# A two-layer graph network kernel on one core: mask in halves by batch, a split moved behind another, one copy sooner, one mask ahead of the sums

## What was changed

In pass 1, the mask is written in two instructions, one for each batch of the pair, and the neighbour products of each batch wait for their own half. The second part of pair 2's messages is written behind the aggregate's second part instead of behind the mask. `gate_hidden(1)` stands behind `ln1_apply(1)` on ScalarE instead of behind `xn_first(1)`; it moves in pass 1 alone, as all other passes take the other branches. Behind the loop, the last mask stands ahead of the sums of the last layer norm of pair 14. The core of the diff:

```diff
@@ ScalarE, loop
                 if i >= 1:
                     ln1_apply(i)
+                if i == 1:
+                    gate_hidden(i)
                 if in_parts(i):
                     mask_first(i)
...
                 elif ahead is not None:
                     xn_first(i)
-                    gate_hidden(i)
@@ VectorE
+            def mask_halves(i):
+                dve.wait_ge(adj_turned, i + 1)
+                dve.wait_ge(exp_ready, i + 1)
+                dve.wait_ge(xn_done, i)
+                for k, done in enumerate((amask_half_ready, amask_ready)):
+                    dst, factor = (tile[:].rearrange("m t (p b n) -> m t p b n", p=2, b=BP)[:, :, :, k]
+                                   for tile in (amask, adjT[i % 2]))
+                    exp = ps[:, DA:DB + 1, :].rearrange("m t (p b n) -> m t p b n", p=2, b=BP)[:, :, :, k]
+                    dve.tensor_tensor(dst, exp, factor, ALU.mult).then_inc(done, 1)
...
                 if i == 1:
                     conv_pair(1, 0)
-                    mask(i)
-                    message_second(2)
-                if i == 1:
+                    mask_halves(i)
                     v_differences(1)
...
                         xn_second(i)
                         agg_second(i)
+                    if i == 1:
+                        message_second(2)
                     if ahead is not None:
                         conv_sum(ahead, 0)
@@ VectorE, tail
+            mask(last)
             dve.wait_ge(y_turned, last)
             tail_variance(TAIL_LN1_WHOLE, WHOLE, y_tiles(last, WHOLE), 4 * LN_EPS)
-            mask(last)
@@ TensorE, neighbours
                     pe.wait_ge(msg_ready, i + 1)
-                    pe.wait_ge(amask_ready, i + 1)
+                    if i != 1:
+                        pe.wait_ge(amask_ready, i + 1)
...
+                if i == 1:
+                    pe.wait_ge(amask_half_ready, 1)
+                    batch_products(HALVES[0], GNI, whole_msg[i], amask)
+                    pe.wait_ge(amask_ready, i + 1)
+                    batch_products(HALVES[1], GNI, whole_msg[i], amask).then_inc(xn_done, 1)
+                    return
```

More of the change, by code:

```diff
@@ L310, in build_program @@
         amask_ready = sem("amask_ready")
+        amask_half_ready = sem("amask_half_ready")
         amask_split = sem("amask_split")
```

## The program it belongs to

```python
# layer 0
h = relu(bn1(conv1(xT))); h = bn2(conv2(h))            # 17 taps
x_conv = relu(h + xT)
s = x @ w_se.T + b_se
A = exp(-dist(s, s)) * mask                             # mask is adj
msg = relu(x @ w_msg.T + b_msg)
x_nmp = A @ msg
gi = concat(x_conv, x_nmp) @ w_ih.T + b_ih ; gh = x @ w_hh.T + b_hh
r = sigmoid(gi_r + gh_r); z = sigmoid(gi_z + gh_z)
n = tanh(gi_n + r * gh_n)
x = layernorm(x + (1 - z) * n + z * x)
# layer 1
h = (1 + eps) * x + adj @ x
x = layernorm(x + relu(h @ W1 + b1) @ W2 + b2)
```

## Baseline

| what | value |
|---|---|
| median of 3 runs | 403.57 us |
| time of the profiled execution | 403.19 us |
| its span | 401.1 us |
| granted TensorE clock, mean | 0.996 |
| TensorE busy | 381.1 us (95%) |
| VectorE busy | 354.4 us (88%) |
| ScalarE busy | 270.9 us (68%) |
| GpSimd busy | 192.3 us (48%) |

### Profiler output for the unedited kernel

One profiled execution on the slowest core, in us unless ns is written; L12 is line 12 of the kernel. 1 busy time (PEld: TensorE's weight loads), 2 busy tenths in 40 slices (PEclk: granted clock), 3 DMA queues, 4 the chain that ended last, 5 costly groups with the idle time before them and its releaser, 6 DMA issues.

```text
span 401.1 us, 7115 instructions
## 1 busy us (share of the span) xinstructions
PE 381.1 (95%) x2355; PEld 335.0 (84%) x2355; DVE 354.4 (88%) x743; ACT 270.9 (68%) x541; POOL 192.3 (48%) x363
## 2 busy tenths in 40 slices
PE   7899998999999999999999999999999999999884
PEld 6899876898788888898888988898889988888653
DVE  6889988899979998899979998899979997795795
ACT  2756466677776778767776778768786777757253
POOL 6362044382626636382635627282645726280624
PEclk9999999999999999999999999999999999999998
DMA  8922121120304021220303021303002020000001
GB/s 234 218 35 49 34 50 30 26 54 29 78 27 80 26 48 36 48 58 29 79 28 78 28 38 43 81 0 79 2 28 53 28 53 2 26 0 29 0 28 52
DMA packets 66441, 19.47 MB, mean 49 GB/s; under 512 B 59699, under 2 KB 66246, under 8 KB 66278
## 3 DMA queue, kind: packets, MB, share of 16 engines
q1 hardware_dynamic: 66110, 17.77, 19.0%
q10 hardware_dynamic: 168, 1.12, 0.8%
q0 software_dynamic: 128, 0.13, 0.4%
HBM read 14.82 MB, written 4.19 MB: 47 GB/s over the span
## 4 chain that ended last, share of the span: by engine, by line
DVE 43%; PE 33%; issue 11%; ACT 7%; POOL 3%; DMA 1%; SPq 1%; DVEq 0%; ACTq 0%
PE ps L1473 6%; PE ps L1475 6%; PE ps L1474 6%; PE ps L1681 5%; DVE yc L1115 4%; DVE st L1196 3%; DVE yT L1189 2%; DVE r_t L1187 2%; DVE st L1202 2%; POOL rstd L600 2%; DVE g L1064 2%; DVE r_t L1179 2%; DVE r_t L1182 2%; DVE amask L1158 2%; ACT x L839 2%
## 5 line engine op out<-in xcount | busy, mean ns | idle before, releaser
L1473 PE MATMUL ps<-v_hi,w_hi 128*128 128x256 f32 x272 | 81.1, 298 | 1.7 <-ACT ghn L805 1.0
L1474 PE MATMUL ps<-v_lo,w_hi 128*128 128x256 f32 x272 | 77.6, 285 | 0.0
L1475 PE MATMUL ps<-v_hi,w_lo 128*128 128x256 f32 x272 | 77.4, 285 | 0.0
L647 POOL TENSOR_TENSOR r_t<-xT,r_t 128x512 f32<-128x512 f32 x15 | 19.2, 1279 | 95.9 <-ACT r_t L816 95.9
L1473 PEld LDWEIGHTS ps<-v_hi,w_hi 128*128 128x128 f32 x272 | 51.3, 189 | 5.7 <-DVE v_lo L1087 1.4
L1474 PEld LDWEIGHTS ps<-v_lo,w_hi 128*128 128x128 f32 x272 | 51.4, 189 | 0.3
L1475 PEld LDWEIGHTS ps<-v_hi,w_lo 128*128 128x128 f32 x272 | 51.4, 189 | 0.0
L607 POOL TENSOR_TENSOR late<-x,b_row 128x512 f32<-128x512 f32 x14 | 18.1, 1294 | 36.0 <-DVE v_t L1053 36.0
L613 POOL TENSOR_TENSOR adjT<-adjT,diag 128x512 f32<-128x512 f32 x16 | 20.8, 1300 | 28.7 <-DVE yT L1189 28.5
L1115 DVE SCALAR_TENSOR_TENSOR yc<-m_pm,ls,yc 128x512 f32<-128x512 f32 x48 | 34.1, 751 | 0.0
L600 POOL TENSOR_TENSOR rstd<-var,minus_half 128x4 f32<-128x4 f32 x29 | 33.9, 1168 | 0.0
(11 more groups left out here) (224 smaller groups left out, 1158.0 us busy)
## 6 DMA issues: line engine op xcount, KB each, us to landing
adj_sq<-in_adj_dram SPq DMA_DIRECT2D x64, 128.0 KB, 2.8
out_dram<-late SPq DMA_DIRECT2D x15, 256.0 KB, 2.1
x_in<-in_x_dram SPq DMA_DIRECT2D x48, 64.0 KB, 2.4
late<-in_L_gnn_conv_w_dram ACTq DMA_DIRECT2D x1, 1088.0 KB, 5.6
x_in<-in_x_dram SPq DMA_DIRECT2D x4, 256.0 KB, 5.7
ih_nat<-in_L_gnn_w_ih_dram SPq DMA_DIRECT2D x1, 384.0 KB, 3.8
gin<-in_L_gnn_W_dram SPq DMA_DIRECT2D x2, 128.0 KB, 3.2
out_dram<-late SPq DMA_DIRECT2D x2, 128.0 KB, 2.0
```

What stands on the lines that cost most here:

```text
L1473: pe.matmul(dst, w_hi[:, block_, :], moving_hi, start=start, stop=False)
L1474: pe.matmul(dst, w_hi[:, block_, :], moving_lo, start=False, stop=False)
L1475: return pe.matmul(dst, w_lo[:, block_, :], moving_hi, start=False, stop=stop)
```

## Timing with the edit

About level: a run takes 0.3% less time than it did.

The changed kernel took 401.86 us (median of 12 runs, 401.49 to 403.44) against 403.3 us (median of 12 runs) for the kernel before: ratio 0.997, 95% interval 0.9958 to 0.9981, so 0.8 to 1.7 us less. The profiled executions took 401.49 and 403.19 us, with spans of 399.4 and 401.1 us. The granted clock was 0.997 and 0.996.

What follows compares the result with a forecast made beforehand. The prediction took TensorE to bound the second iteration, with two standstills. From 403.57 us it took 0.87 us for pass 1 (the first wait's 0.55 us within it) and 0.05 us for the tail: 402.7 us, range 402.2 to 403.4 us.

Steps and rivals of the forecast that it cites:

- First wait: TensorE's 1.56 us wait for the mask in pass 1; with half ready near 60.5, neighbour products start 0.55 us sooner.
- the risk that each half would cost 1.22 us: Pass 1, VectorE: differences start at 62.2, v_lo ends 0.65 us later, time about 404.2 us; slower by over 0.2%: 0.06.
- Second wait: TensorE's 0.95 us wait for ghn in pass 1; v_lo then releases point products near 65.6, 0.87 us sooner, 0.55 included.
- What pass 1 gives is kept to the end: Behind pass 1, TensorE's waits are all under 0.6 us, so the second iteration's gain should last to the end.
- The moved split of the messages costs nothing: Pass 1, VectorE: 0.6 us moves behind h_lo, where convolution gates leave room; xc_lo still ends before they begin.
- Tail, 0.05 us: Behind the loop: mask delays x1 by about 0.36 us; neighbour products start 0.7 us sooner, the aggregate only about 0.05.
- the sum, 403.57 - 0.87 - 0.05: Whole kernel: base time less the 0.87 us of pass 1 and 0.05 us of the tail, giving 402.65 us.

## Afterwards

### Why the kernel gained more than was forecast

The forecast was 402.7 us, 0.92 us below the 403.57 us that three runs of the kernel before had given; the changed kernel took 401.86 us, against 403.3 us before (twelve runs each). So 0.27 us of the miss is the base, and the gain was 1.44 us instead of 0.92 us. The main cause of the gain is the second standstill of TensorE in the second iteration: its point products for the next convolution start 0.94 us sooner after the last product ahead of the mask (6.35 instead of 7.29 us).

- **First wait, neighbour products 0.55 us sooner thanks to the mask in halves.** The size was near: the wait shrank from 1.56 to 1.06 us, as a half took about half of the whole (1.28 us for both, 1.22 us whole), so the risk that each half would cost 1.22 us did not come about. It was rightly counted inside the second wait, not on top of it. But it had no share at all in it: with the mask whole again and all else changed, the stretch took 6.28 us, even less. With the halves, TensorE only waits longer for v_lo, the second part of the next convolution's differences (0.49 us instead of nothing).
- **Second wait, point products 0.87 us sooner, set by v_lo.** The mechanism held, and nearly the size: 0.94 us (the forecast's own two starts, 66.49 and 65.6 us, differ by 0.89). The differences started 0.53 us sooner after the last product ahead of the mask, where 0.5 was forecast. It takes both edits to get all of it. With the split of the messages back in front of the differences, the stretch took 6.96 us and TensorE waited 1.11 us for v_lo. With the copy of ghn back behind that of xn_hi, it took 6.74 us and TensorE waited 0.88 us for ghn. Undone alone, the first costs 0.6 us and the second 0.4 us; against the 7.29 us before, the earlier copy alone still gives 0.33 us and the moved split alone 0.55 us. The split helps even where ghn releases, as ghn is copied behind v_hi, which the differences feed.
- **What pass 1 gives is kept to the end, as TensorE's waits behind it are all under 0.6 us.** It is kept: no later stretch loses more than 0.07 us of the lead. But one of those waits was 0.61 us, for the last whole y, and that one changed.
- **The moved split of the messages costs nothing.** It ran at 66.50 us, and xc_lo still ended (69.11 us) before the convolution gates began (70.88 us).
- **Tail, 0.05 us.** The trace shows 0.10 us: counted from the turn of the last whole y, the mask delayed x1 by 0.23 us, not by 0.36 us, and the neighbour products started 0.88 us sooner; the mask moved alone measured a ratio of 0.9997, which its interval doesn't tell from 1. The idle time moved from the neighbour products (0.71 us) to the aggregate (0.65 us).
- **The step that failed is the sum, 403.57 - 0.87 - 0.05: it lacks a term of 0.35 us, far from any edit, as it put whatever changes between pass 1 and the tail at nothing.** In pass 14 of the kernel before, VectorE stood 0.46 us between the two instructions of the new gate, on the path to the last whole y (layer 0's result for pair 14), for which TensorE waited 0.61 us; in the changed kernel it waited 0.26 us. Writing the mask in two instructions makes VectorE's program one instruction longer, and the gap was absent in all of the kernels with that instruction: 0.79 us from start to start instead of 1.14 us. It was there (1.14 to 1.17 us) in the three kernels with the mask whole and nothing added: the one before, the one with only the tail's mask moved, and the changed one with its mask whole again. One small instruction added to the kernel before, with nothing reordered, also removed it (0.80 us). In every earlier pass of all eight traces the two stand 0.79 to 0.80 us apart. With the base of 403.3 us, this term and the measured 0.94 and 0.10 us, the sum gives 401.91 us.
- **What remains open.** 0.94, 0.35 and 0.10 us make 1.39 us, against 1.44 us between the medians; the interval is 0.8 to 1.7 us, and without the 0.35 us the sum would lie in it too. The timed runs can't resolve the 0.35 us by themselves: the kernel with one more instruction took 0.9991 of the time before (0.998 to 1.0002), and the one with the mask whole, which has the gap, had the same median as the changed kernel (401.9 us). The gap's share rests on the traces. The last 8 KB load of code came at 370.2 us, behind the gap, in the kernel before, and at 364.8 us, ahead of both instructions, in the changed one; it moved likewise with the one added instruction. That a change of code piece is what holds VectorE up is not shown: the load and the gap move together, and the trace doesn't name the engine that the load is for.

Of code loading, the Trainium skill says in its page "Runtime: NRT & Kernel Launch", section "Instruction fetch mechanics", that a sequencer fetches its code in 16 KiB blocks while running the block before, at a cost that is mostly hidden. The loads near these gaps were of 8 KB. If the gap is such a change of block, the trace agrees with mostly hidden in the changed kernel, where nothing stood, and the 0.35 us on the path in the kernel before is an exception.

### What to carry to other kernels

Where an engine is released by the later of two chains, undo each edit by itself. Here the earlier copy and the moved split were worth 0.9 us together and lost 0.4 or 0.6 us of it when the one or the other was missing, while the halved mask shortened a wait by 0.5 us and gained nothing by that; what it brought was the one instruction more. When a far part of the trace moves though no edit touches it, compare the gaps between the same two instructions there: one instruction more or less in an engine's program can put a hold-up of 0.35 us on the path or take it off, and it is worth a run with one needless instruction before the gain is put down to the edit's intent.

### What the runs showed of the hardware

A gap of VectorE between two dependent instructions can be set by how many instructions stand ahead of it. Three kernels that differ in the order of the work had 0.46 to 0.47 us there, and the five that were one instruction longer had about 0.1 us, whichever the instruction was.

VectorE's sums of the convolution took 1.40 us where GpSimd's 1.28 us addition ended within 0.03 us of their start, as in the changed kernel. They took longer when the addition ran into them, as by 0.51 us in the kernel before, where a small write by GpSimd ahead of it had taken 2.74 us instead of 0.61 us in the changed kernel; timelines of GpSimd and VectorE:

```profile
176.53 2.74 POOL L577 TENSOR_TENSOR lr<-msg_pre,lr 128x12 fp32r<-128x12 f32 x1
...
181.04 1.28 POOL L607 TENSOR_TENSOR late<-x,b_row 128x512 f32<-128x512 f32 x1
...
181.81 1.72 DVE L1115 SCALAR_TENSOR_TENSOR yc<-m_pm,ls,yc 128x512 f32<-128x512 f32 x2
```

and in the kernel with the split of the messages put back, 0.67 us into them:

```profile
90.12 1.29 POOL L608 TENSOR_TENSOR late<-x,b_row 128x512 f32<-128x512 f32 x1
...
90.73 1.89 DVE L1118 SCALAR_TENSOR_TENSOR yc<-m_pm,ls,yc 128x512 f32<-128x512 f32 x2
```

The Trainium skill's page "SBUF — State Buffer", section "SBUF: two separate sides", says that a VectorE instruction with two SBUF inputs and a GpSimd instruction that reads SBUF exclude one another on a shared pair of ports for a whole instruction. That the sums took 0.32 and 0.49 us longer agrees with it; each is 0.19 and 0.18 us less than the overlap. An overlap of 0.19 us cost nothing in the kernel with the edits of pass 1 alone:

```profile
359.81 1.30 POOL L608 TENSOR_TENSOR late<-x,b_row 128x512 f32<-128x512 f32 x1
...
360.92 1.41 DVE L1118 SCALAR_TENSOR_TENSOR yc<-m_pm,ls,yc 128x512 f32<-128x512 f32 x2
```

The longer sums came in four of the eight traces, near 91 us in two of them and near 182 and 318 us in the others, so one trace alone can put 0.3 us in the wrong place.
